# Retention heads in groups of four: 32-row score strips, transposed outputs, centred value weights

## The edit

Queries are copied four times for a whole sequence instead of 16 times for each tile: copy c keeps head c of each 32-row strip. A score product takes one 32-row strip of keys and queries and gives four heads; the four strips go to banks 0 to 3. Values and state are padded to 32 columns a head, so that each output product has 32 stationary columns and lands transposed on one of four groups of 32 partitions. ScalarE copies the transposed outputs to SBUF, and four TensorE transposes bring them back token-major. The value weights and bias are centred per head once before the loop, and the mean's steps leave the tile. The prologue is reordered so that the first tile's scores and masks stand between the projections; banks of this stage are fixed. The diff at its core:

```diff
-    [("ident", 128), ("rot1", 4 * S), ("headmask", H1), ("statemask", H1 * (V1 + 1)), ("chunkdecay", 1),
+    [("ident", 128), ("rot1", 4 * S), ("headmask", 4), ("statemask", H1 * (V1 + 1)), ("chunkdecay", 1),
...
                 def scores(g):
                     b, t = divmod(g, NT)
-                    for c in range(4):
-                        pe.wait_ge(qx_ready, 4 * g + c + 1)
-                        bank = take(pe, ("sc", g, c), [(PT1_ready, 4 * g + c + 1)])
-                        pe.matmul(bank[:], kT1[:, b, t * P:(t + 1) * P], qx1[g % 2][:, 4 * c:4 * c + 4, :],
-                                  start=True, stop=True).then_inc(pe_sc, 1)
+                    pe.wait_ge(qkT_ready, 2 * b + 2)
+                    pe.wait_ge(qx_ready, b + 1)
+                    for r in range(4):
+                        bank = take(pe, ("sc", g, r), [(PT1_ready, 4 * g + r + 1)], bank=r)
+                        rows = slice(32 * r, 32 * r + 32)
+                        pe.matmul(bank[:].rearrange("p (c q) -> p c q", c=4), kT1[rows, b, t * P:(t + 1) * P],
+                                  qx1[b][rows, :, t * P:(t + 1) * P], start=True, stop=True).then_inc(pe_sc, 1)
 
                 def outputs(g):
...
                     if t:
                         pe.wait_ge(state_ready, 3 * b + t)
-                        pe.matmul(bank[:, 0:VW], qT1[:, b, t * P:(t + 1) * P], state[:, b, :],
-                                  start=True, stop=False, skip_group_check=True)
-                    for h in range(H1):
-                        if h % 4 == 0:
-                            pe.wait_ge(PT1_ready, 4 * g + h // 4 + 1)
-                        mm = pe.matmul(bank[:, 17 * h:17 * h + 17], PT1[:, g % 2, h, :], v1[:, g, h, :],
-                                       start=(t == 0 and h == 0), stop=(h == H1 - 1), skip_group_check=True)
+                        for r in range(4):
+                            pe.matmul(bank[:, r * P:(r + 1) * P], state[:, b, 4 * r:4 * r + 4, :],
+                                      qT1[:, b, t * P:(t + 1) * P], start=(r == 0), stop=False, skip_group_check=True)
+                    for r in range(4):
+                        pe.wait_ge(PT1_ready, 4 * g + r + 1)
+                        for c in range(4):
+                            mm = pe.matmul(bank[32 * c:32 * c + 32, r * P:(r + 1) * P], v1[:, g, 4 * r + c, :],
+                                           PT1[:, g % 2, 4 * r + c, :], start=(t == 0 and r == 0), stop=(r == 3),
+                                           skip_group_check=True)
...
+                def back(g):
+                    bank = take(pe, ("o1", g), [(on_ready, g + 1)], bank=BANK1["o1"])
+                    pe.wait_ge(oE_ready, g + 1)
+                    transposes(bank, [oE1[:, g % 2, r * P:(r + 1) * P] for r in range(4)]).then_inc(pe_back, 1)
...
-                for s in range(G + 3):
+                for b in range(2):
+                    features(b, b, x_first[b], 16, bank=BANK1["xT"][b])
+                projected(0)
+                values_gates(0)
+                projected(1)
+                key_tokens(0)
+                scores(0)
+                values_gates(1)
+                key_tokens(1)
+                for s in range(1, G + 3):
                     if s < G:
                         scores(s)
-                    if 1 <= s <= G:
+                    if s >= 3:
+                        gathered(s - 3)
+                    if s <= G:
                         outputs(s - 1)
                     if s >= 3:
                         project(s - 3)
+                    if s <= G:
+                        back(s - 1)
...
                 def normalise(g):
...
-                    link(dve.tensor_scalar(mu, total, -1.0, None, ALU.mult))
-                    link(dve.tensor_tensor(den, total, mu, ALU.max))
-                    link(dve.tensor_scalar(den, den, 1.0, None, ALU.max))
+                    total, minus = o[:, :, V1:V1 + 1], a1["ss"].unsqueeze(2)
+                    link(dve.tensor_scalar(minus, total, -1.0, None, ALU.mult))
+                    link(dve.scalar_tensor_tensor(out=den, in0=total, scalar=1.0, in1=minus, op0=ALU.max, op1=ALU.max))
...
-                    link(dve.tensor_reduce(a1["mu"], on1[:], AX, ALU.add))
-                    link(dve.tensor_scalar(mu, mu, 1.0 / V1, None, ALU.mult))
...
-                    dve.tensor_tensor(cen1[:, g % 2], on1[:], mu.to_broadcast([P, H1, V1]), ALU.subtract)\
-                        .then_inc(cen_ready, 1)
...
+            def centre_values():
+
+                dve.wait_ge(loaded[0], 16)
+                dve.wait_ge(rows_loaded[0], 16)
+                done = 0
+                for v, mean in ((w_("vg1")[:, 0:256], a1["den"]), (r_("bvg1")[:, 0:256], a1["ss"])):
+                    heads = v.rearrange("p (h d) -> p h d", h=H1)
+                    dve.tensor_reduce(mean, heads, AX, ALU.add).then_inc(centred1, 1)
+                    dve.wait_ge(centred1, done + 1)
+                    dve.tensor_scalar(mean, mean, 1.0 / V1, None, ALU.mult).then_inc(centred1, 1)
+                    dve.wait_ge(centred1, done + 2)
+                    dve.tensor_tensor(heads, heads, mean.unsqueeze(2).to_broadcast([P, H1, V1]), ALU.subtract)\
+                        .then_inc(centred1, 1)
+                    done += 3
...
-                def expand(g):
+                def expand(b):
...
+                    for c in range(4):
+                        ins = act.activation(qx1[b][:, c, :], qT1[:, b, :], ACT.Copy, scale=c_("headmask")[:, c:c + 1])
+                    ins.then_inc(qx_ready, 1)
...
+                    if s <= G:
+                        g = s - 1
+                        act.wait_ge(pe_o1, g + 1)
+                        if g >= 2:
+                            act.wait_ge(pe_back, g - 1)
+                        evac(oE1[:, g % 2, :], held(("oT1", g))[:]).then_inc(oE_ready, 1)
```

More of the change, by code:

```diff
@@ L95, in build @@
         neg3 = sb("negmax3", [P, 16], F32R)
-        ARENA = 21200
-        STAGING = 19600
+        ARENA = 22600
+        STAGING = 22400
         arena = sb("arena", [P, ARENA])
@@ L119, in build @@
         VW = H1 * (V1 + 1)
[L120 to L123, removed]
+        a1 = carve([("qT", 2 * S), ("kT", 2 * S), ("scaled", 4 * S), ("qx", 4 * S), ("v", G * 512), ("gate", G * 256),
+                    ("kM", 2 * S), ("state", 2 * 512), ("statetmp", VW), ("on", 512), ("sq", 256),
+                    ("cg", 512), ("y", 512), ("yT", 512), ("oE", 1024), ("z", 256), ("den", 16), ("ss", 16),
+                    ("gvar", 32), ("grstd", 32), ("PT", 2 * 2048)])
         qT1 = a1["qT"].rearrange("p (b s) -> p b s", b=2)
@@ L129, in build @@
         kM1 = a1["kM"].rearrange("p (g d) -> p g d", g=G)
-        state = a1["state"].rearrange("p (b d) -> p b d", b=2)
-        cen1 = a1["cen"].rearrange("p (i h d) -> p i h d", i=2, h=H1)
-        on1 = a1["on"].rearrange("p (h d) -> p h d", h=H1)
+        state = a1["state"].rearrange("p (b h d) -> p b h d", b=2, h=H1)
+        on1 = a1["on"].rearrange("p (i h d) -> p i h d", i=2, h=H1)
+        oE1 = a1["oE"].rearrange("p (i s) -> p i s", i=2)
         sq1 = a1["sq"].rearrange("p (h d) -> p h d", h=H1)
@@ L139, in build @@
         grstd1 = a1["grstd"].rearrange("p (i d) -> p i d", i=2)
-        qx1 = [a1[n].rearrange("p (h d) -> p h d", h=H1) for n in ("qx", "scaled")]
+        qx1 = [a1[n].rearrange("p (c s) -> p c s", c=4) for n in ("qx", "scaled")]
         PT1 = a1["PT"].rearrange("p (i h d) -> p i h d", i=2, h=H1)
@@ L222, in build @@
         xM_ready = counter("xM_ready")
[L224 to L226 removed]
+        (pe_qk1, qk1_scaled, qkT_ready, pe_vg, gate_pre, gate_ready, pe_kM, kM_ready, ones_ready, pads1_ready,
+         xb1_ready, qx_ready, pe_sc, PT1_ready, pe_o1, oE_ready, pe_back, pe_kv, state_ready, on_ready, gvar_ready,
+         grstd_ready, cg_ready, y_ready, pe_yT, yT_ready, pe_wo1, z1_ready) = (counter(n) for n in (
              "pe_qk1", "qk1_scaled", "qkT_ready", "pe_vg", "gate_pre", "gate_ready", "pe_kM", "kM_ready",
[L228 to L229 removed]
+             "ones_ready", "pads1_ready", "xb1_ready", "qx_ready", "pe_sc", "PT1_ready", "pe_o1", "oE_ready",
+             "pe_back", "pe_kv", "state_ready", "on_ready", "gvar_ready", "grstd_ready", "cg_ready", "y_ready", "pe_yT", "yT_ready",
              "pe_wo1", "z1_ready"))
@@ L260, in build @@
         last = [None] * 8
-        turn = [0]
+        turn = [4]
         def take(pe, key, until, bank=None):
@@ L346, in build @@
         LN1, LN2, LN3, LN4 = 0, 8, 32, 40
+        BANK1 = {"xT": (4, 5), "qk1": (0, 1, 2, 3), "vg": (4, 5, 6, 7, 5, 6, 7, 4), "kM": (4, 5), "oT1": 4, "o1": 5,
+                 "kv": 6, "yT": 6, "wo1": 7}
+        CENTRED1 = 6
         BANK2 = {"hT": 3, "q": 0, "k": 1, "v": 2, "hs": 3, "qT": 4, "kT": 5, "oT": 3, "PT": (6, 2), "S": (4, 5),
@@ L371, in retention, with projected @@
             def retention():
-                for b in range(2):
-                    features(b, b, x_first[b], 16)
```

(104 more changed lines are left out.)

27 lines of the change are left out of this document (16 added, 11 removed).

## The computation

```python
B, S, D = x.shape            # 4, 512, 128
H = 16; key_dim = 8; head_dim = 16
q = (x @ Wq + bq)            # k likewise, times key_dim ** -0.5; both rotated
v = x @ Wv + bv
g = x @ Wg + bg
qk = einsum('bhsd,bhtd->bhst', qr, kr) * mask      # mask[h]: causal decay, row-normalised
qk = qk / clip(abs(qk.sum(-1, keepdims=True)), 1.0, None)
out = einsum('bhst,bhtd->bhsd', qk, vr)
mu = out.mean(-1, keepdims=True)                   # over the 16 values of a head
var = ((out - mu) ** 2).mean(-1, keepdims=True)
out = (out - mu) / sqrt(var + 1e-05)
return (silu(g) * out) @ Wo + bo
```

## Baseline

| what | value |
|---|---|
| time, median of 3 (range) | 1200.35 us (1196.88 to 1201.92) |
| profiled execution, time and span | 1195.57 and 1193.9 us |
| mean granted TensorE clock | 0.87 |
| TensorE, VectorE, ScalarE, GpSimd busy, share of span | 82%, 58%, 46%, 38% |
| scores L396 up to 115 us, mean of one | 784 ns (x64) |
| masking L857 on VectorE, mean of one | 687 ns (x32) |
| sum, scaling and subtraction of the mean, L888, L889, L892 | 0.42, 0.17, 0.43 us |
| root of a tile's variances on GpSimd, L1541 | 2912 ns |
| head copies L1270 on ScalarE up to 115 us | 37.8 us (x128) |

### One profiled run, no edit

How to read it: one execution, slowest core, us unless ns; L and a number is a source line. 1 busy time by engine, 2 the same in 40 slices (tenths; PEclk the granted TensorE clock), 3 DMA queues, 4 the chain that set the end, 5 groups by cost and what they waited for, 6 DMA issues and landing times.

```text
span 1193.9 us, 19020 instructions
## 1 busy us (share of the span) xinstructions
PE 975.6 (82%) x6640; PEld 603.0 (51%) x6640; DVE 690.4 (58%) x1818; ACT 547.1 (46%) x1234; POOL 448.1 (38%) x457
## 2 busy tenths in 40 slices
PE   6999599879884787899469986998798747878994
PEld 3667266646752344444336663766477424444442
DVE  4576579468766765230346865885697657643203
ACT  3740376457623564541046404763675326645310
POOL 2143488158550322200122444871585503222001
PEclk9877699999995798799879867999899957988997
DMA  9000011011000000000100000100110000000001
GB/s 363 1 1 1 19 24 24 1 27 25 14 2 0 1 2 1 1 1 1 36 3 1 1 0 19 26 22 1 27 31 8 0 1 1 1 1 1 1 1 35
DMA packets 11631, 21.62 MB, mean 18 GB/s; under 512 B 1424, under 2 KB 6928, under 8 KB 11024
## 3 DMA queue, kind: packets, MB, share of 16 engines
q1 hardware_dynamic: 11248, 18.60, 5.3%
q10 hardware_dynamic: 288, 1.79, 0.4%
HBM read 11.87 MB, written 1.05 MB: 11 GB/s over the span
## 4 chain that ended last, share of the span: by engine, by line
PE 55%; DVE 22%; POOL 8%; ACT 6%; issue 6%; DMA 1%; POOLq 1%; SPq 0%; DVEq 0%; ACTq 0%
PE bank L760 9%; PE bank L362 7%; PE bank L396 6%; PE bank L411 5%; DVE arena L1133 4%; PE bank L681 4%; PE bank L456 3%; PE bank L750 2%; DVE arena L994 2%; DVE arena L825 2%; POOL arena L1554 2%; POOL arena L1562 2%; PE bank L648 2%; PE bank L578 2%; PE bank L667 2%
## 5 line engine op out<-in xcount | busy, mean ns | idle before, releaser
L1246 ACT ACTIVATE arena<-bank 128x512 f32<-128x512 f32 (+2 forms) x284 | 136.3, 553 | 179.3 <-PE bank L362 147.3
L362 PE MATMUL bank<-consts_sb,arena 128*128 128x128 f32 x960 | 150.1, 301 | 78.0 <-DVE arena L1125 26.6
L362 PEld LDWEIGHTS bank<-consts_sb,arena 128*128 128x128 f32 x960 | 118.0, 154 | 137.9 <-issue 74.6
L1517 POOL TENSOR_TENSOR rstd<-vareps,neghalf 128x1 f32<-128x1 f32 x96 | 54.3, 566 | 250.0 <-DVE vareps L820 248.5
L1133 DVE TENSOR_REDUCE arena<-bank 128x2 f32<-128x1024 f32 (+3 forms) x128 | 98.1, 818 | 80.4 <-PE bank L635 79.8
L1610 POOL TENSOR_SCALAR_AFFINE_SELECT arena<-arena 128x256 f32<-128x256 f32 x128 | 51.3, 414 | 201.2 <-ACT arena L1428 198.6
L1554 POOL TENSOR_TENSOR arena<-arena,neghalf 128x16 f32<-128x16 f32 x32 | 93.0, 2906 | 85.7 <-DVE arena L996 85.5
L456 PE MATMUL bank<-weights,x_features 128*128 128x512 f32 x192 | 103.4, 664 | 13.6 <-DVE arena L1009 8.0
L760 PE MATMUL bank<-arena,weights 128*128 128x512 f32 x256 | 111.9, 594 | 1.6 <-ACT arena L1484 1.6
L1428 ACT ACTIVATE arena<-bank 128x1024 f32<-128x1024 f32 (+1 forms) x96 | 81.6, 881 | 35.8 <-PE bank L667 35.5
L1355 ACT ACTIVATE arena<-bank,arena 128x128 f32<-128x128 f32 x256 | 69.7, 383 | 49.5 <-DVE arena L1035 49.5
(11 more groups left out here) (164 smaller groups left out, 1757.1 us busy)
## 6 DMA issues: line engine op xcount, KB each, us to landing
arena<-arena SPq DMA_DIRECT2D x56, 130.0 KB, 2.3
weights<-wts_dram SPq DMA_DIRECT2D x1, 2824.0 KB, 19.2
weights<-wts_dram SPq DMA_DIRECT2D x1, 1817.0 KB, 13.2
weights<-wts_dram SPq DMA_DIRECT2D x1, 1561.0 KB, 9.3
x_tokens<-x_dram SPq DMA_DIRECT2D x6, 256.0 KB, 3.1
consts_sb<-consts_dram ACTq DMA_DIRECT2D x1, 1232.5 KB, 7.0
out_dram<-x_inner SPq DMA_DIRECT2D x16, 64.0 KB, 1.5
consts_sb<-consts_dram SPq DMA_DIRECT2D x1, 768.0 KB, 4.5
```

The costliest lines, as they stand in the source:

```text
L362: mm = pe.transpose(bank[:, i * P:(i + 1) * P], src, ident)
L1246: return act.activation(dst, src, ACT.Copy)
```

## Forecast, written ahead of the run

With TensorE's work packed, VectorE was to limit the retention tile at 8.2 us: 40 us saved over sixteen tiles, 14 from earlier first outputs, about 8 taken back, giving 1154 us, range 1136 to 1176.

## On the chip

Run time went down by 5.0%.

The changed kernel takes 1138.94 us (median of 4, 1133.97 to 1142.39) against 1198.62 us (median of 4, 1195.69 to 1201.92): a ratio of 0.9498, interval 0.9446 to 0.955. The profiled execution spans 1134.1 us.

What follows compares the result with a forecast made beforehand.

Steps and rivals of the forecast that it cites:

- The forecast's starting picture: Retention stage, first pass, kernel before: TensorE's matmuls form one unbroken run, 10.98 us from one tile's scores to the next's.
- That 32-row f32 scores and 32-column f32 outputs overlap: Retention tile on TensorE: packed scores take about 1.0 to 1.2 us instead of 5.05, outputs 1.1 to 2 instead of 3.48.
- That VectorE then sets the tile at about 8.2 us: Retention tile: 6.3 us VectorE work, about 0.7 root wait and semaphore gaps; 2.5 us saved a tile, 40 over sixteen.
- the 0.7 that the forecast allowed: Retention tile: VectorE's wait for the group's root on GpSimd, about 0.7 us of the 8.2 us tile.
- The start of each pass: First tile: first outputs some 7 us earlier in each of two passes, 14 us; about 8 taken back for ScalarE and centring.
- The way to slower: TensorE granted half its clock and f32 row groups not overlapping: tile 12 us, kernel 1220 us; slower given 0.03.

## Afterwards

### Why the prediction was right, and which term was off

The forecast was 1154 us (1136 to 1176) and clearly faster; 1138.94 us was measured, near the low end.

**The main cause.** In the kernel before, TensorE filled the retention tile (20.87 of 22 us busy), and score and output products were 8.5 of its 11 us. The change runs them four at a time: scores fell from about 5 to 1.1 us and outputs from 3.5 to 1.0 us a tile, and the pace passed to VectorE with its round trip over GpSimd's root. The period, from one tile's normalising to the next, went from 10.51 to 7.84 us in the first pass. With both packings taken out and everything else of the change kept, the kernel took 1174.67 us instead of 1138.94, TensorE was busy 23.86 of 24 us, and the period was 9.16: the packing is worth 36 of the 60 us. With either one alone taken out the period did not grow (7.75 and 7.79), and the kernel took 1148.74 and 1146.07 us: in steady tiles one packing is enough, the second shows only in the first tile of each pass. The other 24 us, between the kernel before and the changed one without packing, were divided only in part: the centring alone brought the kernel before 7.1 us. The earlier start lies in the rest, and also TensorE's clock, granted at 0.81 in two tiles of the kernel before and at 1.00 without the packing.

**The forecast's starting picture**, one unbroken run of TensorE's matmuls from tile to tile, holds but for a copy on ScalarE between two transposes and the projection (0.39 us, 0.55 with its gaps, at 84.74 us of the chain before).

**That 32-row f32 scores and 32-column f32 outputs overlap** was argued from a later stage of the same kernel, and holds: eight score instructions take 1.07 us against 3.44 with all 128 rows, 32 output instructions 1.01 against 3.61 on one column group. The Trainium skill, TensorEngine Tiling (Array Packing), Key Properties, says that different tiles of the array can load weights and multiply in parallel; the trace agrees, with factors of 3.2 and 3.6. The Trainium skill, TensorEngine Tiling (Array Packing), PSUM Bottleneck, warns that copying out of PSUM may then become the limit; the trace does not show that here, as the four masks that read PSUM (2.48 us of a tile) run while GpSimd's root (2.92 us) is under way.

**That VectorE then sets the tile at about 8.2 us, 2.5 less than before, 20 us a pass**, was close in size: the period fell by 2.67 us, and the way from the first tile's normalising to the eighth's by 18.7 us in the first pass and 16.7 in the second. As a mechanism it is half the story. A tile without a projection takes 6.5 us, of which VectorE is busy 5.6; what closes is a loop of its normalising (2.2 us), GpSimd's root (2.9), and VectorE's gating and state update (1.3), and VectorE waits 0.63 us for the root, close to the 0.7 that the forecast allowed. The normalising is in this loop: with the mean's three operations put back the kernel took 1155.93 us, 1.18 us more a tile for 1.13 us of work and gaps. Taken out of the kernel before, where TensorE was the limit, the same operations brought 7.1 us (4 to 10), so they were worth 17 us with the packing and 7 without. A faster root, or shorter masks, was not tried. The forecast also lacked a wait: a tile with a projection takes up to 8.1 us (10.8 with the next stage's tables in it), as the projection waits for the bank that the last residual reads, and the four transposes that bring the outputs back token-major queue behind it. With the residual taken earlier on VectorE and these transposes ahead of the projection on TensorE the kernel took 1123.08 us. That 6.5 us tiles and longer ones with this wait average to about what was forecast is luck.

**The start of each pass was mis-sized.** The forecast gave 7 us for an earlier first output and took back 4 a pass for the new round trip through ScalarE and for the centring. Measured, the first normalising came 12.9 us earlier in the first pass and 11.1 in the second. In the first pass the first outputs started 9.5 us earlier (29.11 us against 38.58), and the round trip cost nothing on balance: from the first outputs to the normalising it is 2.8 us, copy and transposes included, against 6.1 before, since the unpacked outputs alone took 4.6. Single parts undone moved the first normalising back by 4.5 us (scores on 128 rows), 2.5 (outputs on one group) and 1.5 to 4.5 (first scores behind the projections). The share of the fewer query copies on ScalarE was not tried by itself. The two starts together gave 24 us instead of 6, the steady tiles 35 instead of 40, and the ends of the stages 1. That is 14 of the 15 us by which the forecast was too high; most of the rest is the kernel before, which was taken as 1200.35 us and measured as 1198.62.

**The way to slower** needed half the clock and no overlap together. The overlap held. The granted clock, a mean over stretches at TensorE's two levels of 1.2 and 2.4 GHz, fell to 0.78, and eight score instructions took 2.09 us after an idle stretch instead of 1.07, but this fitted into TensorE's idle time.

### What to carry to other kernels

When one engine fills a stage, look for how far its work must shrink to fall under the next limit, and stop there: here either packing alone did that for the steady tiles. The next limit need not be one engine's busy time. Here it was a loop over two engines, in which VectorE's normalising counted in full while its masks ran beside GpSimd's root. After such a change read the new chain for idle stretches of the engine that was relieved, since they name the next wait: a bank with a single buffer, whose reader stood late in another engine's order, held up the projection and everything queued behind it. Two swaps of program order brought 16 us, about half from this wait and half from filling VectorE's wait for the root. Price the first and last tile of a pipeline separately from the steady ones; each pass pays them, and here the starts were 40% of the gain.

### What the runs showed of the hardware that was not expected

A nearly full TensorE was not always granted its full clock. In the kernel before it was busy 20.87 of 22 us at a granted clock of 0.81, a mean over both of its levels, 1.2 and 2.4 GHz. Each tile there holds a run of 32 output instructions that move 17 columns each. A set of scores took 5.05 us, and over most of it the granted clock was 0.50, the lower level (windows view, columns as in the first section):

```profile
75.20:78.50 3.30, 3.30 (x6) 1.38 (x5) 2.64 (x8) 3.30 (x13) 1.94 (x2) 0.50 0.00 0
```

In the kernel with both packings taken out, whose outputs move 128 columns each, TensorE was busy 23.86 of 24 us at 1.00, the upper level throughout, and the same amount of scores took 3.44 us. So some of what the kernel before lost, up to 1.6 us a tile by these two numbers, was clock and not work. What lowered it was not tried; the two kernels differ in more than their outputs.
